# Another order of turns in the node stages behind the attention and behind the MLP

## The diff under test

The pairs are listed in another order and with other lags in both stages: the newest group comes first in nearly every engine's step. The square root (`norm.root`) stands behind ScalarE's first body and a step later than before, and what follows it moves by a step or more. In `after_mlp` the SBUF slots go from 4 to 6. The bodies are as they were.

```diff
 after_attention
   sync
-            in_turn(GROUPS, (8, store_feat), (5, store_x1), (0, load))
+            in_turn(GROUPS, (0, load), (5, store_x1), (10, store_feat))
   gpsimd
-            in_turn(GROUPS, (2, apply), (0, bias))
+            in_turn(GROUPS, (0, bias), (4, apply))
   tensor
-            in_turn(GROUPS, (4, features), (3, turn_hidden), (1, output), (0, turn_sums))
+            in_turn(GROUPS, (0, turn_sums), (1, output), (5, turn_hidden), (6, features))
   vector
-            in_turn(GROUPS, (1, lambda g: norm.factors(dve, g)), (0, residual))
+            in_turn(GROUPS, (1, residual), (3, lambda g: norm.factors(dve, g)))
   scalar
-            in_turn(GROUPS, (4, take), (3, relu), (1, lambda g: norm.root(act, g)), (0, copy_sums))
+            in_turn(GROUPS, (0, copy_sums), (2, lambda g: norm.root(act, g)), (5, relu), (6, take))
 after_mlp
-        B, D = 4, 2
+        B, D = 6, 2
   scalar
-            in_turn(GROUPS, (6, take_far), (4, relu), (1, lambda g: norm.root(act, g)), (0, normalise))
+            in_turn(GROUPS, (0, normalise), (2, lambda g: norm.root(act, g)), (5, relu), (6, take_far))
   tensor
-            in_turn(GROUPS, (5, linear), (4, turn_hidden), (1, turn))
+            in_turn(GROUPS, (0, turn), (5, turn_hidden), (6, linear))
   vector
-            in_turn(GROUPS, (4, own_rows_), (1, lambda g: norm.factors(dve, g)), (0, residual))
+            in_turn(GROUPS, (0, residual), (2, lambda g: norm.factors(dve, g)), (6, own_rows_))
   gpsimd
-            in_turn(GROUPS, (1, apply), (0, bias))
+            in_turn(GROUPS, (0, bias), (3, apply))
```

## The computation

```python
x = x + _L0_gnn_ref(h, ...)                      # attention; ends in out @ Wo.T + bo
h = jnp.maximum(_layernorm(x, axis=-1), 0.0)
x = x + _L1_gnn_ref(h, W, attn_l, attn_r, ...)   # begins with feat = x @ W.T, el, er
h = jnp.maximum(_layernorm(x, axis=-1), 0.0)
x = x + _L2_gnn_ref(h, ...)                      # an MLP with batch norms; ends in _bn(...)
h = jnp.maximum(_layernorm(x, axis=-1), 0.0)
x = x + _L3_gnn_ref(h, edge_index, W, b)         # cat([x, agg]) @ W.T + b
```

## The kernel as it stood

| what | value |
|---|---|
| time, median of 3 runs | 4708.55 us (4707.99 to 4708.86) |
| profiled execution's own time | 4714.05 us |
| its span | 4712.3 us |
| busy of the span: PE, DVE, ACT, POOL | 3276.4, 2572.4, 1820.0, 2682.4 us |
| starts of line 1482 (DVE, `after_attention`), 98 times | 1879.5 to 2282.7 us |
| starts of line 2241 (DVE, `after_mlp`), 98 times | 3793.2 to 4169.4 us |

### Profiler output for the unedited kernel

How to read it: one execution, slowest core, us unless ns; L and a number is a source line. 1 busy time by engine, 2 the same in 40 slices (tenths; PEclk the granted TensorE clock), 3 DMA queues, 4 the chain that set the end, 5 groups by cost and what they waited for, 6 DMA issues and landing times. The chain is left out here.

```text
span 4712.3 us, 74697 instructions
## 1 busy us (share of the span) xinstructions
PE 3276.4 (70%) x15619; PEld 2577.8 (55%) x15620; DVE 2572.4 (55%) x7632; ACT 1820.0 (39%) x4057; POOL 2682.4 (57%) x3428
## 2 busy tenths in 40 slices
PE   0125666666663998777899962777888867867676
PEld 0112333355553887666799961565444346656666
DVE  6965666544444433555455547655776667742222
ACT  0003444355552665444200001333555645544443
POOL 0006777677773333777677751334882057767777
PEclk9987999987776999999755556999999989986656
DMA  8907999988884998788433332775667867765554
GB/s 211 246 18 215 297 292 292 283 270 252 256 250 131 290 286 269 250 256 258 145 107 109 107 83 98 245 238 180 202 202 228 282 211 238 241 215 150 151 151 118
DMA packets 699668, 980.26 MB, mean 208 GB/s; under 512 B 76345, under 2 KB 396559, under 8 KB 697374
## 3 DMA queue, kind: packets, MB, share of 16 engines
q1 hardware_dynamic: 474566, 533.21, 36.6%
q10 hardware_dynamic: 153832, 260.30, 17.4%
q0 software_dynamic: 70976, 183.89, 13.9%
HBM read 541.25 MB, written 435.86 MB: 207 GB/s over the span
## 5 line engine op out<-in xcount | busy, mean ns | idle before, releaser
L1370 POOL TENSOR_SCALAR n_hid<-n_x,n_rs,n_nb 128x128 f32<-128x128 f32 x1176 | 510.2, 448 | 258.6 <-DVE n_nb L1362 258.3
L786 PE MATMUL l_ps<-l_m,l_hot 128*128 x1568 | 354.3, 403 | 155.7 <-DVEq L772 155.2
L2327 POOL DMA_INDIRECT l_m<-all_P,l_pay x391 | 390.1, 998 | 124.8 <-issue 90.8
L927 POOL DMA_INDIRECT n_ea<-all_ea_by_edge,n_idx x392 | 371.9, 949 | 133.6 <-issue 119.1
L1557 POOL DMA_INDIRECT gf_f<-all_feat,gf_pay x392 | 376.1, 960 | 122.5 <-issue 119.2
L1107 PE MATMUL sc_ps<-sc_q,sc_hot_t 128*128 x1568 | 321.0, 375 | 177.4 <-ACTq L1088 176.0
L1048 POOL DMA_INDIRECT sc_kv<-all_kv,sc_pay x392 | 374.4, 955 | 120.0 <-issue 117.9
L949 PE MATMUL n_ps_o<-all_wall,n_hidt 128*128 128x400 f32 (+1 forms) x782 | 328.7, 562 | 158.9 <-DVE n_o L967 158.6
L786 PEld LDWEIGHTS l_ps<-l_m,l_hot 128*128 128x128 f32 x1568 | 311.6, 297 | 198.9 <-issue 198.1
L1107 PEld LDWEIGHTS sc_ps<-sc_q,sc_hot_t 128*128 128x128 f32 x1568 | 285.9, 267 | 213.1 <-issue 211.7
L1609 PEld LDWEIGHTS gf_ps_e<-att_node_er,gf_hot_t 128*128 128x128 f32 x1568 | 354.1, 330 | 2.1 <-issue 2.0
(11 more groups left out here) (382 smaller groups left out, 7147.9 us busy)
## 6 DMA issues: line engine op xcount, KB each, us to landing
all_kv<-n_o SPq DMA_DIRECT2D x130, 396.0 KB, 3.5
all_sums<-bs_y ACTq DMA_DIRECT2D x98, 514.0 KB, 4.2
n_x<-all_x SPq DMA_DIRECT2D x196, 256.0 KB, 3.5
mlp_z<-all_turned SPq DMA_DIRECT2D x108, 256.0 KB, 4.3
all_turned<-mlp_y ACTq DMA_DIRECT2D x108, 256.0 KB, 3.9
sc_q<-all_q SPq DMA_DIRECT2D x98, 272.0 KB, 4.8
all_q<-n_o SPq DMA_DIRECT2D x130, 204.0 KB, 4.2
all_feat<-n_feat SPq DMA_DIRECT2D x98, 264.0 KB, 2.7
```

The lines of the kernel that those rows point to most:

```text
L786: nc.tensor.matmul(ps[:, bass.ds(node[q], width)], hot[:, h, q, :], flat[:, bass.ds(tile[q], width)], start=False, stop=True, skip_group_c ...
L927: pool.indirect_dma_start(ea[:, r % ES, q, :], None, t["ea_by_edge"], bass.IndirectOffsetOnAxis(ap=idx[:, e:e + 1].bitcast(U32), axis=0)). ...
L1370: ins = self.nc.gpsimd.tensor_scalar(out[:, q, :], x[:, q, :], self.rs[:, s, q:q + 1], self.nb[:, s, q:q + 1], ALU.mult, ALU.add)
L2327: pool.indirect_dma_start(m[:, e % RING, :], None, t["P3"], bass.IndirectOffsetOnAxis(ap=pay[:, e:e + 1].bitcast(U32), axis=0)).then_inc(g ...
```

## Expected

The prediction took the DMA to hold `after_attention` at 3.55 us a group (-57 us) and a newly serial step to bound `after_mlp` (+157 us). Together +100 us gave 4809 us, range 4765 to 4845 us.

## On the chip

The kernel now needs 2.9% more time.

The kernel became slower: 4844.34 us (median of 4 runs, 4843.41 to 4846.46) against 4708.27 us (median of 4 runs), a ratio of 1.029 with a 95% interval of 1.0272 to 1.0308. The profiled execution has a span of 4844.7 us, 132.4 us more than before.

A forecast was written before the change was run, and what follows sets the result against it.

The forecast's parts named there:

- Direction and ring: In `after_mlp`, `take_far` waits through `own_rows_` and `linear` for the same step's `normalise`, making steps serial; slower given 0.91.
- Size of the ring: In `after_mlp`, six serial durations of 5.32 us plus about 0.15 of handoffs, against 3.88 us a group: +157 us.
- the loop of 4.1 us: In `after_attention`, copy, product, addition, statistics and root run serially, 4.13 us a group; opening it gives -57 us.
- this floor of the DMA and its margin: In `after_attention`, full DMA engines need 3.3 us a group; 3.55 us taken, since the DMA won't be wholly full.
- The extra slots: In `after_mlp`, the two extra SBUF slots don't help, as the loop is not one of buffers.
- The sum: Both stages together: -57 us in `after_attention` and +157 us in `after_mlp` make +100 us, 4809 us.

## Review

### Why the prediction was right, with two terms too small

The main cause of the measured outcome: in the stage behind the MLP the new order makes each step serial, a ring through ScalarE, TensorE and VectorE, and with that ring TensorE's granted clock falls to half for a part of the step. This stage went from 3.88 to 6.22 us a group (+227.4 us of span), and the first stage gave back 98.8 us. With `take_far` one step later and the stores two steps later, and all else of the change kept, the kernel took 4541.22 us, 161.1 us less than before; with `after_mlp` put back alone it took 4603.34 us.

- **Direction and ring.** The prediction said that `take_far`, last in ScalarE's step, waits through `own_rows_` and `linear` of equal lag for `normalise` of its own step, so that nothing overlaps. Right: with `take_far`'s and the stores' lags raised, the stage ran at 3.15 us a group, and raising the stores' lag alone left it at 6.22 us.
- **Size of the ring.** The prediction added the six durations, 5.32 us, and 0.15 us of handoffs, for 5.47 us and +157 us. With ten more transposes a step on TensorE, which kept its clock at 1.00 and left the ring closed, a turn took 5.04 us: 0.49 us from `take_far` to `normalise`, 0.86 to `turn`, 0.49 to `turn_hidden`, 0.43 to `linear`, 2.04 to `own_rows_`, 0.73 to `take_far`. A turn of the changed kernel itself that kept the full clock lasted 5.04 us too. The mean over the stage was 4.91 us a group, as the first steps have no `linear` yet; that is +100 us of span, not +157. Neighbours on one engine overlap, so starts, not durations, add up: 0.66 us of `turn` cost 0.49 us, and 0.60 us of `turn_hidden` 0.43 us.
- **The clock.** The sum had no term for it; it used `linear` at 1.99 us, measured at a clock of 1.00. In the changed stage the clock was 0.76 in the mean and one `linear` took 3.42 us. With the ten more transposes a step TensorE's idle stretch went from 2.17 to 1.13 us, the clock to 1.00, `linear` to 1.89 us and the kernel from 136.1 to 8.3 us above the one before. In the span this term is 6.22 - 4.91 = 1.31 us a group, +127 us: more than the ring itself. The page "TensorE: Matmul & The Clock Gate" of the Trainium skill, section "Part 1: The HAM clock gate", says that the clock follows how busy the engine has been and has two levels, 1.2 and 2.4 GHz; the run with more transposes agrees, and a turn of the changed stage shows windows at 0.50 and at 1.00. Why single turns with the same 2.17 us of idle time differ, `linear` taking 1.89 us in one and 3.42 in another, stays open.
- **The first stage.** The prediction said that the square root ahead of the copy closes the loop of 4.1 us, and that opening it gives 57 us, as the DMA would hold the stage at 3.55 us. The mechanism was right: putting the root behind the copy in the old kernel, and nothing else, gave 90.7 us. The size was not: the stage went to 3.14 us a group, as the DMA moved 334 GB/s, against 252 before, where the prediction took about 315 GB/s (252 over a share of 0.80) for full and then a margin on top. What failed there was this floor of the DMA and its margin. The new limit lies near the 3.0 us of PE and POOL that the prediction named as well: they were busy in 97 and 94% of the time, and no engine waited for a transfer in that stretch. Which of them limits isn't shown, and the DMA's share read 1.04, so it can't be far behind.
- **The extra slots.** That B = 6 wouldn't help fits: the ring opened by lags with the same six slots. The new order with four slots was not run.
- **The sum.** -57 and +157 were forecast, -99 and +227 came. The first was 42 us too small; in the second the ring was 57 us too large and 127 us of clock were missing, together 70 us too small. The first two errors offset most of the third, which is why +100 met +136 within the range, and only just: 4844.34 us lies 0.7 us under its upper end. The direction and the ring were understood; that the time fell within the range was in part luck.

### What to carry to other kernels

When a software pipeline is written as lists of (lag, body), look at each wait across engines: if producer and consumer (here `linear` and `take_far`) have equal lags, the producer stands last in its step and the consumer last in its own, and the step's first body feeds that producer's engine, then the step is serial. A lag one larger on the consumer cost nothing here, but then check the queue too: a load that stands behind a store inherits the store's waits, and here that second ring kept the stage at 5.37 us where both lags together gave 3.15 us. Put a body that waits for a far engine behind the copy that feeds the next group; this one swap was worth 90.7 us. A stage that turns serial also leaves TensorE idle in every step, so price its matmuls with the chance that the clock falls, not at the duration measured in a full pipeline: here 1.89 us became 3.42 us.

### What the runs showed of the hardware that was not expected

- Adding 10 transposes to each of 98 steps made the changed kernel 128 us faster, by the clock: 0.76 to 1.00 in that stage, with TensorE's idle stretch before `turn` at 1.13 us in place of 2.17 us.
- The clock is not low where TensorE is idle: the idle stretch of 2.17 us in the changed kernel shows a granted clock of 1.00, and the fall comes in the busy stretch behind it, some 0.8 us after TensorE has begun again in the turn shown.
- In the first stage after the change the small VectorE operation on 128x4 elements (line 1362) took 1118 ns in the mean, where its mean in this stage before was 162 ns. The timeline shows it beside POOL's addition:

```profile
2063.00 1.28 POOL L1433 TENSOR_TENSOR n_x<-n_x,all_bo 128x512 f32<-128x512 f32 x1
...
2063.13 1.17 DVE L1362 SCALAR_TENSOR_TENSOR n_nb<-n_mv,n_rs 128x4 f32<-128x4 f32 x1
```

Both end at about 2064.3 us: the small operation was held until POOL's was done. The page "SBUF — State Buffer" of the Trainium skill, section "SBUF: two separate sides", says that a VectorE operation with two SBUF inputs and a GpSimd operation that reads SBUF lock a shared port pair for a whole instruction; this trace agrees: here VectorE reads two tiles in SBUF, `n_mv` and `n_rs`, and GpSimd `n_x` and `all_bo`. It cost no time that these runs can show, since the run with only root and copy swapped, with a VectorE busy time of 194.54 us in 270 us against 258.31 us, wasn't faster (3.20 against 3.14 us a group).
